# A four-layer network on eight cores: entry norms merged into the recurrent gate, output-norm rows applied ahead of the norm, and large transfers issued later

**Profile.** One profiled execution on the slowest core, in us unless ns is written; L12 is line 12 of the kernel. 1 busy time (PEld: TensorE's weight loads), 2 busy tenths in 40 slices (PEclk: granted clock), 3 DMA queues, 4 the chain that ended last, 5 costly groups with the idle time before them and its releaser, 6 DMA issues. The chain is left out here.

```text
span 841.3 us, 14000 instructions; the slowest of 8 cores (822.9 to 841.3 us)
## 1 busy us (share of the span) xinstructions
PE 700.8 (83%) x4441; PEld 425.0 (51%) x4441; DVE 527.2 (63%) x2127; ACT 364.1 (43%) x950; POOL 121.4 (14%) x248
## 2 busy tenths in 40 slices
PE   1499699999948899946979989899648999986996
PEld 0244345666634456633645656466225566653654
DVE  3858236666542777746868999979535677504543
ACT  2244336655533666622444444423134466634221
POOL 0020003434402233314200000000131000000000
PEclk9999799999978999985859999959859799976999
DMA  5240088500022400000532242420024200000000
GB/s 130 52 111 0 3 129 149 174 2 2 2 59 74 129 1 2 1 7 15 118 75 65 59 92 60 90 66 0 7 82 133 93 2 3 1 2 1 1 1 12
DMA packets 45432, 42.12 MB, mean 50 GB/s; under 512 B 15360, under 2 KB 36256, under 8 KB 45232
## 3 DMA queue, kind: packets, MB, share of 16 engines
q1 hardware_dynamic: 45360, 41.24, 21.1%
HBM read 39.45 MB, written 7.01 MB: 55 GB/s over the span
## 5 line engine op out<-in xcount | busy, mean ns | idle before, releaser
L903 POOL TENSOR_SCALAR a_probs<-a_probs,a_rinv 128x512 f32<-128x512 f32 (+3 forms) x128 | 76.6, 611 | 143.1 <-DVE a_rinv L1095 143.1
L1668 DVE TENSOR_TENSOR_SCAN d_results<-l_terms,l_bounds 128x81 f32<-128x81 f32 (+9 forms) x256 | 81.5, 319 | 5.0 <-ACT l_terms L2213 1.7
L1680 DVE TENSOR_TENSOR l_terms<-d_gram,d_results 128x6 f32<-128x6 f32 (+9 forms) x525 | 75.0, 196 | 0.1
L956 PEld LDWEIGHTS ps<-ident,a_probs 128*128 128x128 f32 x416 | 44.7, 140 | 43.2 <-POOL a_probs L903 38.0
L945 PE MATMUL ps<-a_KT,a_QT 64*128 64x512 f32 (+3 forms) x256 | 64.5, 561 | 1.9 <-ACT a_probs L1022 1.0
L1082 DVE TENSOR_REDUCE a_top<-ps 128x1 f32<-128x512 f32 x64 | 41.3, 686 | 36.9 <-PE ps L945 36.9
L956 PE MATMUL ps<-ident,a_probs 128*128 128x128 f32 x416 | 59.1, 280 | 5.8 <-ACT a_PT L1035 3.2
L1022 ACT ACTIVATE a_probs<-ps,a_top 128x512 f32<-128x512 f32 x64 | 43.4, 684 | 41.1 <-DVE a_top L1082 41.1
L969 PE MATMUL ps<-a_PT,a_V 128*64 128x128 f32 x832 | 59.2, 280 | 0.0
L2903 ACT ACTIVATE a_PT<-ps 128x512 f32<-128x512 f32 (+1 forms) x96 | 45.4, 528 | 31.8 <-PE ps L2743 20.1
L2011 PE MATMUL ps<-l_w,d_hT 128*128 128x128 f32 x256 | 50.8, 318 | 2.7 <-ACT d_hT L2151 1.4
(11 more groups left out here) (452 smaller groups left out, 1444.0 us busy)
## 6 DMA issues: line engine op xcount, KB each, us to landing
d_gram<-grams SPq DMA_DIRECT2D x28, 336.0 KB, 3.7
copies<-table SPq DMA_DIRECT2D x1, 5120.0 KB, 36.8
bias<-copies SPq DMA_DIRECT2D x4, 1024.0 KB, 12.5
l_w<-in_L_ffn_W_dram SPq DMA_DIRECT2D x16, 256.0 KB, 5.9
bias<-in_all_latents_dram SPq DMA_DIRECT2D x8, 256.0 KB, 5.5
l_keys<-key_rows SPq DMA_DIRECT2D x8, 256.0 KB, 5.2
l_wg<-in_L_ffn_wg_dram SPq DMA_DIRECT2D x8, 192.0 KB, 5.3
l_wu<-in_L_ffn_wu_dram SPq DMA_DIRECT2D x8, 192.0 KB, 5.4
```

Source lines behind the costliest of these rows:

```text
L903: nc.gpsimd.tensor_scalar(probs[:, n % PROBS, 0:width], probs[:, n % PROBS, 0:width], rinv[:, n:n + 1], 1.0, ALU.mult, ALU.mult).then_inc( ...
L956: last = nc.tensor.transpose(c.ps[T_BANK + side][:, k * P:(k + 1) * P], probs[:, n % PROBS, k * P:(k + 1) * P], c.ident[:])
L1668: return nc.vector.tensor_tensor_scan(line(results, p % (2 * PAIR)), line(terms, term_at(p)), line(bounds, bound_at(p)), 0.0, ALU.subtract ...
L1680: return nc.vector.tensor_tensor(to, coefs, both(p).unsqueeze(2).unsqueeze(3).broadcast_to([P, 2, n, 3]), ALU.mult)
```

**Timings so far.**

| what | before |
|---|---|
| time, median of 3 runs | 839.75 us |
| time of the profiled execution | 843.35 us |
| its span on the slowest core (core 7) | 841.3 us |
| spans of the 8 cores | 822.9 to 841.3 us |
| mean granted TensorE clock, core 7 | 0.894 of full |
| busy: PE, DVE, ACT, POOL | 83%, 63%, 43%, 14% |

**Task.**

```python
x = L0_attn_latents                       # (8, 512, 128)
xn = _layernorm(x)                        # no gain, no shift
s = _L0_attn_ref(xn, gamma, beta, ...)    # normalises xn again, 16 heads of 64, no mask
g = _silu(_L0_ffn_ref(xn, ...))
x = x + s * g
...
def _L0_ffn_ref(x, wf, uf, bf, wi, ui, bi, wc, uc, bc, wo, uo, bo, in_c):
    def step(c, xt):                      # eight steps, one for each batch element
        ft = sigmoid(xt @ wf.T + c @ uf.T + bf)
        it = sigmoid(xt @ wi.T + c @ ui.T + bi)
        gt = tanh(xt @ wc.T + c @ uc.T + bc)
        return ft * c + it * gt, None
    c_final, _ = lax.scan(step, c0, x)
    return tanh(x @ wo.T + c_final @ uo.T + bo)

def _L1_attn_ref(...):                    # 16 heads, one shared key and value, bias by position:
    h = silu(layernorm(pos @ pb_w0 + pb_b0, ...)); h = silu(layernorm(h @ pb_w1 + pb_b1, ...))
    ...                                   # bias = h @ pb_w2 + pb_b2, by query minus key
    return layernorm(out @ Wo, out_ln_g, out_ln_b)

def _L1_ffn_ref(x, W1, b1, W2, b2):       # weights rounded to -1, 0, 1 by their mean absolute value
    ...
```

**Modification.** The load stage, the constants stage, "n0" and `norm_all` are gone as stages. `front_stage` takes their work in: ten units of four blocks (the eight batch elements, the own tokens, the own tokens again) are measured, normalised, transposed and copied, the first few ahead of the recurrence and the others between its steps, with the norm's blocks split between VectorE and ScalarE. Loads have a semaphore for each batch element, ScalarE's queue issues the recurrence weights, and TensorE runs 8 products that nothing reads at the start. The final two products of the gate accumulate in one bank. Rounding of L1's weights moves from between the recurrence steps into the projections of L0's attention, and so does the silu of L0's gate. In L1's attention GpSimd multiplies the gate by the gain row and adds gate times shift row to x, so that "n2" does neither; "n2" gets 10 products that nothing reads. The position table's round trip and the loads of the L2 experts wait for 16 scores in their attentions, the L3 expert loads for the first sums of theirs.

```diff
--- before.py
+++ after.py
+def norm_stage(nc, c, name, combine, folded=False, second=None, early=()):
+    if folded:
...
+            if combine and not folded:
                 @block.gpsimd
                 def _(pool):
-                    if affine_s is not None:
-                        pool.wait_ge(loaded, 16 * len(rows))
                     for g in range(GROUPS):
-                        s, gate = c.s[:, span(g), :], c.g[:, span(g), :]
-                        if affine_s is not None:
-                            wait_normed(pool, ("s", g))
-                            nc.gpsimd.tensor_tensor(s, s, over_blocks(rows[0][0][:], BLOCKS),
-                                                    ALU.mult).then_inc(gained, 1)
-                            pool.wait_ge(gained, g + 1)
-                            nc.gpsimd.tensor_tensor(s, s, over_blocks(rows[1][0][:], BLOCKS),
-                                                    ALU.add).then_inc(pool_done, 1)
-                        else:
-                            nc.gpsimd.tensor_tensor(gate, s, gate, ALU.mult).then_inc(pool_done, 1)
+                        gate = c.g[:, span(g), :]
+                        nc.gpsimd.tensor_tensor(gate, c.s[:, span(g), :], gate, ALU.mult).then_inc(pool_done, 1)
...
-                    dve.wait_ge(pool_done, g + 1)
-                    if affine_s is not None:
+                    if folded:
+                        wait_normed(dve, ("s", g))
                         chain.link(nc.vector.tensor_tensor(gate, s, gate, ALU.mult))
+                    else:
+                        dve.wait_ge(pool_done, g + 1)
                     chain.link(nc.vector.tensor_tensor(x, x, gate, ALU.add))
...
+                    if folded and items[i - 1][0] == "s" and kind == "x":
+                        finish(i - 1)
                     if kind == "x" and combine:
                         add_up(g)
...
+                if folded:
+                    for i in (place["s", 1], place["x", 0]):
+                        pe.wait_ge(var_ready, i + 1)
+                        unread_products(nc, c, c.ps[7], 5)
...
-def recurrent_gate(nc, c, work, position, ternary, ahead=()):
+OWN, AGAIN = CORES, CORES + 1
+UNITS_TO_NORM = CORES + 2
+GATES = 3
+GATE_BANKS = 5
+TURN_BANK = 5
+ROOTS = {0: (0, 1), 1: (1, 2), 2: (2, 3), 3: (3, 4), 4: (4, 5), "after_2": (5, 8), "after_5": (8, 9), "after_6": (9, 10)}
+def front_stage(nc, c, work, position, ternary, gamma, beta, ahead=()):
...
+                c.early.issue(sp, *[f"tokens{b}" for b in range(5)])
+                c.early.issue(sp, "position")
+                c.early.issue(sp, "tokens5", "tokens6", "tokens7", "own")
+                sp.dma_start(gain_col[:], column(gamma)).then_inc(rows_loaded, 16)
+                sp.dma_start(shift_col[:], column(beta)).then_inc(rows_loaded, 16)
+                c.early.issue(sp, "gate_output", "ternary")
...
+                def turn(u):
+                    wait_normed(pe, u)
+                    if u >= 2:
+                        pe.wait_ge(copied, 1 if u == 2 else u)
+                    for q in range(QB):
+                        last = nc.tensor.transpose(turn_bank(u)[:, q * P:(q + 1) * P], target(u)[:, q, :], c.ident[:])
+                    last.then_inc(turned, 1)
...
                 def from_input(t):
-                    if t >= 2:
-                        pe.wait_ge(gated, 3 * (t - 1))
+                    pe.wait_ge(copied, t + 1)
                     for k, n in enumerate("fic"):
-                        nc.tensor.matmul(c.ps[3 * (t % 2) + k][:], wt["w" + n][:], allT[:, t, :], start=True,
+                        product = GATES * t + k
+                        if product >= GATE_BANKS:
+                            pe.wait_ge(gated, product - GATE_BANKS + 1)
+                        nc.tensor.matmul(c.ps[product % GATE_BANKS][:], wt["w" + n][:], allT[:, t, :], start=True,
                                          stop=False)
+                pe.wait_ge(narrowed, 1)
+                unread_products(nc, c, c.ps[7], 8)
+                turn(0)
+                turn(1)
+                pe.wait_ge(work.loaded, 16 * work.n_loads)
                 from_input(0)
                 for t in range(CORES):
                     pe.wait_ge(cready, t + 1)
                     for k, n in enumerate("fic"):
-                        nc.tensor.matmul(c.ps[3 * (t % 2) + k][:], wt["u" + n][:], cT[:, t % 2, :], start=False,
-                                         stop=True).then_inc(cpart, 1)
+                        nc.tensor.matmul(c.ps[(GATES * t + k) % GATE_BANKS][:], wt["u" + n][:], cT[:, t % 2, :],
+                                         start=False, stop=True).then_inc(cpart, 1)
+                    turn(t + 2)
+                    if t == 3:
+                        turn_hidden(0)
+                    if t == 4:
+                        second_hidden()
+                    if t == 5:
+                        pe.wait_ge(pos_added, 2)
+                        pe.wait_ge(summed, 2)
+                        nc.tensor.matmul(c.ps[7][:, 0:2], c.ones[:], row_sum[:], start=True, stop=True).then_inc(spread, 1)
+                    if t == 6:
+                        pe.wait_ge(scale_read, 1)
+                        turn_hidden(1)
                     if t + 1 < CORES:
                         from_input(t + 1)
-                    if t == 0:
-                        turn_hidden(0)
-                    if t == 1:
-                        pe.wait_ge(pos_opened, 1)
-                        pe.wait_ge(summed, 2)
-                        nc.tensor.matmul(c.ps[7][:, 0:2], c.ones[:], row_sum[:], start=True, stop=True).then_inc(spread, 1)
-                    if t == 2:
-                        pe.wait_ge(scale_read, 1)
-                        second_hidden()
-                    if t == 6:
-                        turn_hidden(1)
...
+                c.early.issue(act, "recurrence")
+                wake(ACT.Sqrt)
+                root_of(0)
+                root_of(1)
+                apply_to(0)
+                copy(0)
+                root_of(2)
+                apply_to(1)
+                root_of(3)
+                copy(1)
+                apply_to(2)
+                root_of(4)
+                act.wait_ge(woken, 1)
+                wake(ACT.Sigmoid)
...
+                    if t in (2, 5, 6):
+                        root_of(f"after_{t}")
+                        if t == 2:
+                            root_of_hidden(0)
+                        if t == 5:
+                            root_of_hidden(1)
+                        act.wait_ge(woken, waked)
+                        wake(ACT.Sigmoid)
+                        waked += 1
+                    copy(t + 2)
+                    if t == 3:
                         open_hidden(0)
-                    if t == 4:
-                        root_of(1)
-                open_hidden(1)
-                for b in range(NB):
-                    act.wait_ge(h_added, b + 1)
-                    g = c.g[:, b * QB:(b + 1) * QB, :]
-                    nc.scalar.activation(g, g, ACT.Tanh).then_inc(tanhed, 1)
+                    if t == 6:
+                        open_hidden(1)
+                    if t + 3 < UNITS_TO_NORM:
+                        apply_to(t + 3)
...
-                act.wait_ge(tanhed, NB)
-                nc.scalar.activation(c.g[:], c.g[:], ACT.Silu).then_inc(tanhed, 1)
...
+                def measure(u):
+                    if u <= OWN:
+                        dve.wait_ge(work.came[u], 16)
+                    else:
+                        wait_normed(dve, OWN)
+                    for q in range(QB):
+                        chain.mark(nc.vector.bn_stats(unit_stats[:, u, q, :], source(u)[:, q, :]))
+                    chain.wait()
+                    for q in range(QB):
+                        chain.mark(nc.vector.bn_aggr(unit_mv[:, u, q, :], unit_stats[:, u, q, :]))
+                    chain.wait()
+                    nc.vector.tensor_scalar(root[:, u], unit_mv[:, u, :, 1:2], LN_EPS, None, ALU.add).then_inc(var_ready, 1)
+                def normalise_unit(u):
+                    dve.wait_ge(root_ready, u + 1)
+                    chain.link(nc.vector.reciprocal(factor[:, u], root[:, u]))
+                    nc.vector.scalar_tensor_tensor(out=shift[:, u], in0=unit_mv[:, u, :, 0:1], scalar=-1.0,
+                                                   in1=factor[:, u], op0=ALU.mult, op1=ALU.mult).then_inc(factor_ready, 1)
+                    dve.wait_ge(factor_ready, u + 1)
+                    for q in range(QB // 2):
+                        last = nc.vector.tensor_scalar(target(u)[:, q, :], source(u)[:, q, :], factor[:, u, q, :],
+                                                       shift[:, u, q, :], ALU.mult, ALU.add)
+                    last.then_inc(dve_applied, 1)
...
+                measure(0)
+                measure(1)
+                normalise_unit(0)
+                measure(2)
```

(141 more changed lines are left out.)

289 lines of the change are left out of this document (129 added, 160 removed).

**Predicted.** Bound first by stage order, with TensorE the bound inside the recurrence. Front 26.5, norm "n2" 4.5 and clock 2 sum to 33 us off 839.75, so 807 us, range 796 to 822.

**After the run.** Run time went down by 3.9%.

The kernel is faster by 3.9%: the ratio of its time to that of the kernel before is 0.9611, with a 95% interval of 0.9549 to 0.9673, or 807.1 us on the scale of 839.75. Its median over five runs is 827.12 us (806.47 to 867.67): in three of the five, pairs of cores ran at a lower granted clock and took up to 68 us longer than the quickest core, and the ratio leaves such executions out.

What follows compares the result with a forecast made beforehand.

Steps and rivals of the forecast that it cites:

- The front: Recurrence and its surroundings: 35 us from the earlier first state, less 11 in the steps, plus 2.5 behind them, 26.5 us gained.
- the norm behind L1's attention: Norm "n2": without GpSimd's wait for the rows' transfer and its two operations per half, 4.5 us gained.
- the 2 us for the clock: Behind norm "n2", where the clock is 0.50 of full: products that nothing reads may give back 2 us.
- the recurrence would begin some 35 us sooner: Start of the kernel: first state needs one or two elements prepared, so comes at about 19 us instead of 54.2.
- a step of the recurrence: Each step grows from 5.4 to 7.0 us by transposes (1.3 us) and VectorE norm work (2.5 us); seven cost 11 more.
- the stretch behind the recurrence: Last state to first projection copy on VectorE, 14.8 us: about 3.5 us drop out, about 1 returns later, 2.5 gained.
- Later issue of the large transfers: Large transfers issued later are off the path: no gain.
- The strongest way to the other side: Crowded recurrence steps leave TensorE gaps, the clock falls to half, eight steps lose about 48 us: 855 us in total.

**Why the prediction was right, and where its terms were off.**

- The main cause of the 3.9% is the new front, which starts the recurrence after the first elements and does the other norms between its steps: the stages up to the end of L0's gate fell from 102.2 to 76.2 us. With the old front and every other part of the change the kernel kept 0.9988 of the time before (0.9946 to 1.0029). With the front alone the median core took 806.9 us (of the four whose granted clock was not lowered to 0.81 in L0's attention), against 828.8 before and 802.0 with the whole change.
- The forecast of 807 us agrees with 0.9611 of 839.75, 807.1 us. That the two agree to 0.1 us is luck. The front gave more than its 26.5 us and the norm behind L1's attention more than its 4.5, the 2 us for the clock did not come, and a loss in L1's attention had not been thought of. The ratio goes by the slowest core; between the median cores the gain is 26.8 us, not 33.
- The forecast said that the recurrence would begin some 35 us sooner, with its first state at 19 us. On the slowest cores it came at 23.9 in place of 53.6 us, 29.7 us sooner (28.5 between the medians of the cores). This term was too large by 5 us. The trace shows what stood on the way. ScalarE's queue issued ten transfers up to 7.9 us, and the first root waited for the table load behind them. The last of the ten landed at 15.1 us here, and six of the eight cores began their first input product only with this landing, after 0.6 to 3.2 us of waiting. The core that waited for 3.2 us had its first state last, at 28.0. The first two input products then took 2.08 and 1.90 us, against 1.02 for later ones. The granted clock was 0.62 on this core from 11 to 20 us, but it is not shown to be the reason: on the core that waited longest the same products took 2.08 and 1.92 us at a clock of 1.00, and before the change they took 2.05 and 1.91, also at 1.00. The eight products that nothing reads ran from 5.0 to 8.6 us; five of eight cores were at 0.54 to 0.62 from 11 to 20 us all the same.
- The forecast said that a step of the recurrence would grow from 5.4 to 7.0 us. It grew to 6.3 (44.3 us for seven). The transposes were taken at 1.3 us from a row of a norm stage, where they came as two pairs with a wait between them; back to back on TensorE at full clock the four take 0.43. TensorE stayed the bound, busy for 6.00 of 6 us in a middle step, and VectorE's norm work fitted beside it (5.72 of 6). Only the last step was bound by something else: two table loads, the second hidden layer and the second norm's application stand ahead of its gates on ScalarE, and it took 7.8 us (68.19 - 60.39).
- The forecast gave the stretch behind the recurrence 2.5 us. It gave 6.0 on the slowest cores: from the last state to the first projection copy on VectorE 9.5 us in place of 15.5 (5.1 between the medians of the cores). One stage of products and one addition less, and a silu whose table load now runs beside the projections, were undersized. With it the front comes to 29.7 - 6.3 + 6.0 = 29.4 us between the two slowest cores, where 26.5 was forecast; between median cores the stages up to the gate's end give 26.0, and L0's attention 1.7 more.
- The forecast gave the norm behind L1's attention 4.5 us; it gave 5.3 (15.5 to 10.2), as its GpSimd steps and its wait for the rows went away.
- The forecast gave 2 us for the clock behind that norm, by the products that nothing reads. This step failed: the clock was 0.50 from 356 to 362 us, as it was behind the norm before, and the stage that follows took 201.0 us in place of 199.3.
- Not forecast at all was that L1's attention would take 108.9 us in place of 104.3. Its first scores leave TensorE gaps, and there the granted clock is 1.00 on some cores and 0.50 on others, in identical code. Before, one core of eight was at half; after, seven for part or all of the stretch. GpSimd's new work is not needed for it: without that work, and with the front alone, all four cores compared took 108.1 to 111.3 us. The moment does not settle it either: with the old front and the rest changed the stage began when it did before, and five of eight cores took 108.8 us or more; with the norms moved ahead of the recurrence, so that it began some 13 us later than with the whole change, four of eight took about 104. The cause stays open. The Trainium skill, "TensorE: Matmul & The Clock Gate", section "What's actually happening", says that the window in which activity is judged runs freely and does not begin anew with a kernel. The traces agree in so far as the same instructions get either clock, from core to core. The 4.6 us lost here cancel most of the 5.3 us won in the norm behind it.
- Inside the front the gain has two halves. With all eight norms ahead of the recurrence the front ended at 89.8 us. So 12.4 us of the 26.0 come with the merged stages (fewer barriers, no wait for all eight elements, the own tokens' norms between the steps, a shorter end), and 13.6 us with the eight elements' norms between the steps. The parts of the 12.4 were not told apart.
- Later issue of the large transfers was forecast to give nothing. L0's attention takes 135.1 us with them early or late.
- The strongest way to the other side was named as a granted clock at half within crowded steps. It did not happen: the clock was 1.00 from 20 to 68 us, and TensorE was busy for 44.9 of these 48 us, with its gaps in the last step.
- A cost that the forecast did not name shows in whole executions. With the front alone they took 831.77 to 846.13 us, and with the new front but all norms ahead of the recurrence 838.17 to 884.55, a ratio of 1.002 (0.9942 to 1.0097) to the kernel before. In each trace of these two, pairs of cores ran L0's attention at a granted clock of 0.81, 158 us in place of 135, which takes back most of what the front gives. With the old front and the rest changed, ten executions took 837.97 to 841.97 us, and its trace has no such pair. Whether the new front makes this lowering more frequent was not tested, and its cause stays open.

**What to carry to other kernels.**

When a serial loop waits for a preparation of all its inputs, prepare the first and put the others between its steps; the price is only what the added work costs on the engine that bounds a step, and it is to be read from a stretch where that engine is not waiting. Look also at the granted clock of every core in the stages that were not changed: here the same attention took 104 or 108 to 111 us from core to core, and another took 135 or 158.

**What the runs showed of the hardware that was not expected.**

- A change of ScalarE's tables there and back cost two loads of 1.28 us and almost nothing else: root, second load and next function followed within 0.02 us (59.21, 60.51, 60.73, 62.03). The Trainium skill, "ScalarE: Activation LUTs", section "What ACT_TABLE_LOAD costs", gives about 1.28 us for the load and a further 1.38 us of drain; the trace agrees with the first and shows no such pause between these instructions.
